# Output projection of the attention heads moved into the second expert stage's preparation

**Profiler page.** The page is one execution under the profiler, slowest core; times in us unless marked ns, Lnnn a source line. Parts: engine busy times, 40 slices in busy tenths (PEclk is TensorE's granted clock), DMA queues, the critical chain, the costliest instruction groups (busy, mean ns, idle before and its releaser), DMA issues. The chain is left out here.

```text
span 3071.0 us, 77897 instructions
## 1 busy us (share of the span) xinstructions
PE 2635.5 (86%) x25776; PEld 2026.8 (66%) x25776; DVE 2524.7 (82%) x4228; ACT 1876.2 (61%) x3247; POOL 2164.3 (70%) x1419
## 2 busy tenths in 40 slices
PE   5999999976677777777777777499999999999998
PEld 3777777754455555555555555277777777777776
DVE  5777777768899999999999999377777776777776
ACT  4666666645456666565666656266666666666665
POOL 3666666646799999999999999556666666751256
PEclk9999999988899999999999999789999999999999
DMA  3000000025111111111111111200000000000001
GB/s 115 1 1 0 0 0 0 1 86 133 41 36 36 33 33 32 31 35 31 31 32 33 31 31 28 112 1 1 0 0 0 0 0 1 0 1 1 0 18 38
DMA packets 85574, 77.02 MB, mean 25 GB/s; under 512 B 62832, under 2 KB 71408, under 8 KB 83952
## 3 DMA queue, kind: packets, MB, share of 16 engines
q1 hardware_dynamic: 83360, 71.35, 8.3%
q10 hardware_dynamic: 2128, 4.62, 0.4%
HBM read 50.76 MB, written 25.17 MB: 25 GB/s over the span
## 5 line engine op out<-in xcount | busy, mean ns | idle before, releaser
L1499 POOL TENSOR_TENSOR heads_e<-heads_e,heads_inverse 128x2048 f32<-128x2048 f32 x256 | 1049.1, 4104 | 96.0 <-ACT heads_inverse L1464 92.3
L1472 ACT ACTIVATE heads_e<-heads_score 128x1024 f32<-128x1024 f32 x512 | 511.2, 1024 | 385.2 <-PE heads_score L1369 371.4
L1423 DVE TENSOR_REDUCE heads_top<-heads_score 128x64 fp32r<-128x1024 f32 x512 | 601.9, 1220 | 11.4 <-PE heads_score L1359 11.4
L1430 DVE TENSOR_REDUCE heads_total<-heads_e 128x128 f32<-128x2048 f32 x256 | 583.9, 2281 | 0.0
L709 POOL TENSOR_TENSOR late_h_low<-late_h,late_h_high 128x512 fp32r<-128x512 f32 x256 | 330.2, 1290 | 210.9 <-ACT late_h_high L634 210.4
L1369 PE MATMUL heads_score<-heads_top,heads_minus 128*128 128x512 f32 x1024 | 365.4, 450 | 132.0 <-DVE heads_top L1423 126.1
L709 POOL TENSOR_TENSOR moea_h_low<-moea_h,moea_h_high 128x512 fp32r<-128x512 f32 x256 | 330.3, 1290 | 208.7 <-ACT moea_h_high L634 208.0
L1382 PE MATMUL heads_heads<-heads_e,heads_values 128*32 128x128 f32 x8192 | 290.9, 281 | 114.5 <-ACT heads_heads_out L1454 112.4
L1369 PEld LDWEIGHTS heads_score<-heads_top,heads_minus 128*128 128x128 f32 x1024 | 160.9, 191 | 284.2 <-DVE heads_top L1423 265.1
L1359 PEld LDWEIGHTS heads_score<-heads_queries,heads_keys 128*128 128x128 bf16 x8192 | 266.8, 100 | 112.7 <-issue 75.3
L1359 PE MATMUL heads_score<-heads_queries,heads_keys 128*128 128x64 bf16 x8192 | 304.9, 196 | 32.3 <-DMA heads_queries<-thirds_q 18.4
(11 more groups left out here) (269 smaller groups left out, 6067.8 us busy)
## 6 DMA issues: line engine op xcount, KB each, us to landing
heads_keys<-thirds_k SPq DMA_DIRECT2D x512, 32.0 KB
heads_queries<-thirds_q SPq DMA_DIRECT2D x512, 32.0 KB
thirds_q<-heads_in_thirdsq SPq DMA_DIRECT2D x48, 128.0 KB, 2.3
thirds_k<-heads_in_thirdsk SPq DMA_DIRECT2D x48, 128.0 KB, 2.3
xT<-in_xT SPq DMA_DIRECT2D x16, 256.0 KB, 2.7
x_kept<-xT SPq DMA_DIRECT2D x1, 4096.0 KB, 13.3
heads_kept<-heads_heads_out SPq DMA_DIRECT2D x256, 16.0 KB
heads_out_heads<-heads_kept SPq DMA_DIRECT2D x4, 1024.0 KB, 14.1
```

Of the source, the lines that this page charges most:

```text
L1423: nc.vector.tensor_reduce(top[half][:, :], score[slot][:, :].rearrange("p (b q) -> p q b", b=BATCH), AX.X, ALU.max).then_inc(top_done, 1)
L1430: nc.vector.tensor_reduce(total[slot % 2][:, :], e[slot][:, :, :, :].rearrange("p a q t -> p q a t"), AX.XY, ALU.add).then_inc(summed, 1)
L1472: nc.scalar.activation(e[c][:, :, half * HALF:(half + 1) * HALF, :], score[slot][:, :].rearrange("p (a t q) -> p a q t", a=BATCH // 2, t=2 ...
L1499: nc.gpsimd.tensor_tensor(e[piece][:, :, :, :], e[piece][:, :, :, :], inverse[piece % 2][:, :].unsqueeze(1).unsqueeze(3).broadcast_to([P, ...
```

**Starting point.**

| what | before |
|---|---|
| time, median of 3 | 3074.4 us |
| the profiled execution's own time / its span | 3072.81 us / 3071.0 us |
| busy over the span: PE, DVE, POOL, ACT | 86%, 82%, 70%, 61% |
| 1937 to 1984 us (`head_output`), 47 us long: PE busy, clock granted | 19.31 us, 0.71 of full |
| 2000 to 2030 us (second experts, first tile): PE busy, clock granted | 27.38 us, 0.72 of full |
| 2100 to 2200 us (second experts): PE, DVE, POOL, ACT busy | 99.41, 76.51, 66.44, 65.26 us |

**Task.**

```python
x = x + 0.5 * moe(layernorm(x))      # 32 routed and 8 zero experts, top 6
x = x + attn(layernorm(x))           # 16 heads of 8; softmax over the query axis
x = x + 0.5 * moe(layernorm(x))      # the same weights again
x = x + 0.5 * ffn(layernorm(x))
x = x + attn_1(layernorm(x))
x = x + 0.5 * ffn(layernorm(x))

def attn(x, Wq, bq, Wk, bk, Wv, bv, Wo, bo):
    ...
    heads = jnp.einsum('hbqk,bkhd->bqhd', attn, V).reshape(B, S, dm)
    return heads @ Wo.T + bo
```

**Modification.**

`head_output` is deleted. The experts of the late block get the heads and x in DRAM as sources, and four steps more in their preparation: o_high (ScalarE), o_low (GpSimd), o_project (TensorE, three passes) and o_add (VectorE). Tiles 0 and 1 take them ahead of the loop; tile t + 2 takes them in units 3, 3, 5 and 6 of tile t, ahead of its copy in unit 9. SyncE loads the heads and x a tile at a time, with two buffers for the heads.

```diff
+    OUTPUT = dict(o_high=3, o_low=3, o_project=5, o_add=6)
...
+            self.o_bank = [sh.y, sh.up[2]]
...
+            elif self.OUTPUT.get(s) == u and not beyond(t, 2):
+                prepare(s, t + 2, parity)
+
+    def output_bank(self, t):
+
+        return self.o_bank[t] if isinstance(t, int) and t < 2 else self.sh.bank
+
+    def sync_heads(self, sync):
+        for t in range(TILES):
+            wait(sync, self.heads_loaded, t * 16)
+            wait(sync, self.o_low_done, t - 1)
+            sync.dma_start(self.heads_in[t % 2][:, :],
+                           column(self.heads, t)).then_inc(self.heads_loaded, 16)
+            wait(sync, self.x_loaded, t * 16)
+            sync.dma_start(column(self.k.xT, t), column(self.source, t)).then_inc(self.x_loaded, 16)
...
+            if s == "o_high":
+                act.wait_ge(self.heads_loaded, (t + 1) * 16)
+                wait(act, self.o_projected, t - 1)
+                nc.scalar.activation(self.o_high[parity][:, :], self.heads_in[parity][:, :],
+                                     ACT.Copy).then_inc(self.o_high_done, 1)
+            elif s == "copy":
+                if self.heads is not None and not beyond(t, 0):
+                    act.wait_ge(self.o_added, t + 1)
...
+            if s == "o_low":
+                pool.wait_ge(self.o_high_done, t + 1)
+                nc.gpsimd.tensor_tensor(self.o_low[parity][:, :], self.heads_in[parity][:, :],
+                                        self.o_high[parity][:, :],
+                                        ALU.subtract).then_inc(self.o_low_done, 1)
...
+            prepare("o_low", 0, 0)
+        prepare("deviation", 0, 0)
+        if self.heads is not None:
+            prepare("o_low", 1, 1)
+        for s, t in (("low", 0), ("deviation", 1), ("diagonals", 0)):
...
+            if s == "o_add":
+                dve.wait_ge(self.o_projected, t + 1)
+                dve.wait_ge(self.x_loaded, (t + 1) * 16)
+                nc.vector.scalar_tensor_tensor(column(k.xT, t), self.output_bank(t)[:, :],
+                                               k.biases[:, 3:4], column(k.xT, t), ALU.add,
+                                               ALU.add).then_inc(self.o_added, 1)
...
+            if s == "o_project":
+                pe.wait_ge(self.o_low_done, t + 1)
+                pe.wait_ge(self.o_high_done, t + 1)
+                if not (isinstance(t, int) and t < 2):
+                    norm.wait_back(pe, t)
+                three_passes(nc, self.output_bank(t)[:, :], k.proj_part(3),
+                             (self.o_high[parity][:, :], self.o_low[parity][:, :])
+                             ).then_inc(self.o_projected, 1)
...
+            prepare("o_project", 0, 0)
+        prepare("turn", 0, 0)
+        if self.heads is not None:
+            prepare("o_project", 1, 1)
+        for s, t in (("back", 0), ("logits", 0), ("turn", 1)):
...
-def head_output(nc, k, prefix):
...
-        experts = Experts(nc, k, m, sh, None, True)
+        experts = Experts(nc, k, m, sh, k.x_dram, True, k.heads_dram)
...
+            experts.sync_heads(sync)
...
-        head_output(nc, k, "heads_out_")
```

More of the change, by code:

```diff
@@ L605, with __init__ @@
                  cut_rest=10, diagonals=10, w_turn=11, w_copy=11, share=12, share_copy=12)
-    def __init__(self, nc, k, m, sh, source, followed):
+    OUTPUT = dict(o_high=3, o_low=3, o_project=5, o_add=6)
+    def __init__(self, nc, k, m, sh, source, followed, heads=None):
         self.nc, self.k, self.sh, self.source, self.followed = nc, k, sh, source, followed
+        self.heads = heads
+        if heads is not None:
+            self.heads_in = [m.sb(f"heads_in{i}", [P, TILE], F32) for i in range(2)]
+            self.o_high = [m.sb(f"o_high{i}", [P, TILE], F32R) for i in range(2)]
+            self.o_low = [m.sb(f"o_low{i}", [P, TILE], F32R) for i in range(2)]
+            self.o_bank = [sh.y, sh.up[2]]
+            (self.heads_loaded, self.o_high_done, self.o_low_done, self.o_projected,
+             self.o_added) = m.sems("heads_loaded o_high_done o_low_done o_projected o_added")
         self.router = Router(nc, k, m, sh.norm, sh.route)
@@ L640, in prepare @@
         def prepare(s, t, parity):
-            if s == "copy":
-                if self.source is not None:
+            if s == "o_high":
[6 more added lines that the diff above has]
+                    act.wait_ge(self.o_added, t + 1)
+                elif self.source is not None and not beyond(t, 0):
                     act.wait_ge(self.x_loaded, (t + 1) * 16)
@@ L664, in scalar @@
         steps = ("copy", "high", "exp", "w_copy", "share_copy", "rows")
-        for s, t in (("copy", 0), ("rows", 0), ("high", 0), ("copy", 1), ("exp", 0), ("rows", 1)):
+        if self.heads is not None:
+            steps += ("o_high",)
+            prepare("o_high", 0, 0)
+        prepare("copy", 0, 0)
+        if self.heads is not None:
+            prepare("o_high", 1, 1)
+        for s, t in (("rows", 0), ("high", 0), ("copy", 1), ("exp", 0), ("rows", 1)):
             prepare(s, t, t)
@@ L690, in prepare @@
         def prepare(s, t, parity):
-            if s == "deviation":
+            if s == "o_low":
[3 more added lines that the diff above has]
+                                        ALU.subtract).then_inc(self.o_low_done, 1)
+            elif s == "deviation":
                 wait(pool, norm.normed, t)
@@ L701, in gpsimd @@
         steps = ("low", "diagonals", "deviation")
-        for s, t in (("deviation", 0), ("low", 0), ("deviation", 1), ("diagonals", 0)):
+        if self.heads is not None:
+            steps += ("o_low",)
+            prepare("o_low", 0, 0)
+        prepare("deviation", 0, 0)
+        if self.heads is not None:
+            prepare("o_low", 1, 1)
+        for s, t in (("low", 0), ("deviation", 1), ("diagonals", 0)):
             prepare(s, t, t)
@@ L722, in vector @@
     def vector(self, dve):
-        nc, sh, norm, router, units = self.nc, self.sh, self.sh.norm, self.router, self.UNITS
+        nc, k, sh, norm, router, units = (self.nc, self.k, self.sh, self.sh.norm, self.router,
+                                          self.UNITS)
         router.chain(dve)
@@ L729, in prepare @@
         def prepare(s, t, parity):
-            if s == "moments":
+            if s == "o_add":
[4 more added lines that the diff above has]
+                                               ALU.add).then_inc(self.o_added, 1)
+            elif s == "moments":
                 wait(dve, norm.offset_done, t)
@@ L753, in vector @@
                  "moments", "aggregate")
-        for s, t in (("moments", 0), ("aggregate", 0), ("shift", 0), ("moments", 1),
+        if self.heads is not None:
+            steps += ("o_add",)
+            prepare("o_add", 0, 0)
+        for s in ("moments", "aggregate"):
+            prepare(s, 0, 0)
+        if self.heads is not None:
+            prepare("o_add", 1, 1)
+        for s, t in (("shift", 0), ("moments", 1),
                      ("aggregate", 1), ("total", 0), ("choose", 0), ("search", 0),
@@ L805, in prepare @@
         def prepare(s, t, parity):
-            if s == "turn":
+            if s == "o_project":
[6 more added lines that the diff above has]
+                             ).then_inc(self.o_projected, 1)
+            elif s == "turn":
                 norm.turn(pe, t)
@@ L820, in tensor @@
         steps = ("back", "logits", "w_turn", "share", "turn")
-        for s, t in (("turn", 0), ("back", 0), ("logits", 0), ("turn", 1)):
+        if self.heads is not None:
+            steps += ("o_project",)
+            prepare("o_project", 0, 0)
+        prepare("turn", 0, 0)
+        if self.heads is not None:
+            prepare("o_project", 1, 1)
+        for s, t in (("back", 0), ("logits", 0), ("turn", 1)):
             prepare(s, t, t)
```

**Forecast.** The prediction took the output stage as bound by its serial chain with no engine full, and the second experts by TensorE; -31.9 + 9.8 + 2 = -20.1 us gave 3054 us, range 3046 to 3063.

**After the run.** About level: a run takes 0.49% more time than it did.

| what | before | after |
|---|---|---|
| time, median of 5 runs each | 3074.4 us | 3089.7 us (3087.8 to 3094.2) |
| ratio to before, 95% interval | | 1.0049 [1.0035, 1.0064] |
| span of the profiled execution | 3071.0 us | 3092.4 us |

A forecast was written before the change was run, and what follows sets the result against it.

The forecast's parts named there:

- The separate stage goes: Between heads and second experts: first copy starts some 7.3 us after the heads' load is issued, not 39.2; 31.9 us gone.
- The second tile's steps: Ahead of the loop: they come on the 11 us chain from copy to first gate product, estimated to add 2 us.
- Three passes for 14 tiles: In the second experts, which TensorE fills: three passes take 0.70 us a tile, adding 9.8 us over 14 tiles.
- The steps on ScalarE, GpSimd and VectorE: In the second experts: 0.63, 1.3 and 0.75 us a tile should stay hidden on engines idle a quarter to a third.
- strongest way to a slower kernel: Second experts: late chain holds TensorE 2.11 us in each of 14 tiles, 29.5 us more, about 3084 us; slower: chance 0.04.

**Why the prediction was wrong.**

The forecast was 3054 us and a gain of 20.1; the kernel took 3089.7 us, 15.3 more than before. The main cause is a wait of TensorE in the second experts: in unit 5 (of the 16 rounds of gate, up and down products of a tile), in 14 tiles, it stands until GpSimd has made the low part of a later tile's heads. This lengthens the stage by 1.8 us in 13 of these tiles and 1.2 in the first, 24.4 us in all, of which the waits count 22.0 as idle. With the product and the add put one unit later and nothing else changed, the wait was 0.0 and the time 3064.6 us; with high and low put one unit earlier instead, the wait was again 0.0 and the time 3061.2 us (a clock that rose earlier at the start of the stage is 2.3 and 3.9 us of these two gains).

Step by step:

- *The separate stage goes, and the first copy of the second experts comes 31.9 us earlier against the end of the heads.* Right: 46.3 us between the last eviction of the heads and the first copy became 14.6, which is 31.8 less.
- *The second tile's steps lengthen the chain ahead of the loop by 2 us.* Right: from the first copy to the first gate product 11.05 us became 12.5.
- *Three passes for 14 tiles cost 9.8 us in a stage that TensorE fills.* Right where nothing waits: with all four steps put ahead of the routing's dense units, the stage was 10.2 us longer than before (629.5 against 619.3). In the changed kernel the passes took 0.80 us a tile rather than 0.70.
- *The steps on ScalarE, GpSimd and VectorE fall on engines that are idle for a quarter to a third of the stage, and should stay hidden.* This step failed. The idle share is a mean over the stage, and what counted was when the result came. The changed stage is 43.2 us longer, with 36.8 us of idle TensorE where there were 7.5: 24.4 us are the delay by the low part, 6.8 a second one by the routing's weights, and 11.2 the passes.

The trace of the kernel before had the place where that step breaks. In its timeline, in units 3 to 5 of one tile:

```profile
2203.20 0.62 ACT L634 ACTIVATE late_h_high<-late_h 128x512 fp32r<-128x512 f32 x1
...
2203.84 1.28 ACT L462 ACT_TABLE_LOAD   x1
...
2205.13 0.31 ACT L462 ACTIVATE late_route<-late_z 128x160 f32<-128x160 f32 x1
2205.46 1.28 ACT L673 ACT_TABLE_LOAD   x1
...
2207.25 0.62 ACT L634 ACTIVATE late_h_high<-late_h 128x512 fp32r<-128x512 f32 x1
...
2207.95 2.63 POOL L709 TENSOR_TENSOR late_h_low<-late_h,late_h_high 128x512 fp32r<-128x512 f32 x2 [2.76 <-ACT late_h_high L634]
...
2209.06 0.39 PE L264 MATMUL late_y<-late_h_high,wd_high 128*128 128x512 f32 x1
2209.29 0.40 PE L262 MATMUL late_gate<-late_high,wg_low 128*128 128x512 f32 x1
```

ScalarE loads two tables of 1.28 us around the routing's exponential, so GpSimd's low parts of units 3 and 4 come late, at 2207.95, one behind the other. A new step behind that of unit 3 could not start before about 2209.2 nor end before 2210.5, while TensorE would want its result at 2209.29, ahead of the next gate product: at least 1.2 us of wait for each tile were to be read there, by this estimate some 17 of the 20.1 us that the forecast gained. The 0.61 us of the new high part, which stands between the two table loads, add to it: with that step alone one unit earlier, the waits fell from 22.0 to 14.6 us and the time to 3079.8 us.

The second, smaller cause is on VectorE. Its 0.75 us for the add in unit 6 stand among the routing's steps, and TensorE now waits 6.4 us in all for the routing's weights (the thirds, L525), where it did not wait before. Two of the routing's steps, before:

```profile
2212.80 0.07 DVE L488 MEMSET late_best<- 128x8 f32 x1
...
2214.35 0.08 DVE L495 MATCH_VALUE_LOAD late_marked<-late_best,late_biased 128x8 f32 x1
```

The same two after, with the add between them, and the wait that follows:

```profile
2206.50 0.07 DVE L488 MEMSET late_best<- 128x8 f32 x1
...
2206.78 0.75 DVE L783 SCALAR_TENSOR_TENSOR xT<-late_bank,biases,xT 128x512 f32 x1 [0.22 <-issue]
...
2208.78 0.08 DVE L495 MATCH_VALUE_LOAD late_marked<-late_best,late_biased 128x8 f32 x1
...
2215.99 0.29 DVE L525 CAST late_thirds<-late_route 128x128 bf16<-128x128 f32 x1
...
2216.34 0.42 PE L541 MATMUL late_route<-identb,late_thirds 128*96 128x128 bf16 x4 [0.54 <-DVE late_thirds L525]
```

From the first step to the second it was 1.55 us and is 2.28, later by 0.73, and TensorE stands for 0.54 behind it. No run moved the add by itself, so its share is read from the trace and not isolated. With all four steps put ahead of the routing's steps that wait, too, was 0.0, and the kernel took 3055.5 us, 19.3 us less than before in the same runs and close to the forecast of 3054: the sum of the forecast held for a kernel without the waits. As its strongest way to a slower kernel the prediction named this very mechanism, a late chain that holds TensorE in every tile, at 2.11 us a tile and 3084 us, and gave it and all other slower ways a chance of 0.04; what it lacked was the look at unit 5 that would have raised it.

**What to carry to other kernels.**

When work goes into the spare time of engines, ask of each consumer when its operand is ready and when it wants it, on the timeline of the very unit, and leave the idle shares aside: GpSimd was idle for a third of this stage, yet a step of 1.3 us placed behind one late instruction held TensorE for 1.8 us in 13 of 14 tiles. Put a producer ahead of whatever is already late on its engine (here the low part behind two table loads), or its consumer one unit further on; in a stage that another engine fills, one unit decided between a loss of 15 us and a gain of 10 to 14, of which 2 to 4 us go with the clock.

**What the runs showed of the hardware.**

A change of ScalarE's table cost 1.28 us and hardly more: the load at 2203.84 in the kernel before, shown above, starts 0.02 us after the activation ahead of it (2203.20) has ended, and the exponential starts at 2205.13, 0.01 us after the load. The Trainium skill, ScalarE: Activation LUTs, section What ACT_TABLE_LOAD costs, gives about 1283 ns for the load, with which the trace agrees, and a drain of about 1380 ns on top, which the trace does not show here.
